# Main stage in steps of 1024 columns, rings of two places, residual from the resident x

## The edit

QB, the blocks of a step, goes from 4 to 8: two steps a tile, 1024 columns an instruction. e_hi and e_lo get two places in place of four (adjT keeps four), so `round_e` of step n now waits for the matmuls two steps back. `round_e` and `rest_e` run one step ahead in place of two, `mask_e` two in place of three. The copies of x that were loaded anew for the residual (x_res) go; the residual reads the x that stays in SBUF. xT_hi, xT_lo and a_prod of the first stage share space with e_hi, e_lo and e_full. The coefficients, bias and attention of a tile are all added in the first step of the next tile, its residual in the second step of the tile after. moments gets four places.

```diff
-    QB = 4
+    QB = 8
...
-        e_hi = sb("e_hi", [P, 4, QB * P], F32R)
-        e_lo = sb("e_lo", [P, 4, QB * P], F32R)
-        x_res = sb("x_res", [P, 2, D])
+        e_hi = sb("e_hi", [P, 2, QB * P], F32R)
+        e_lo = sb("e_lo", [P, 2, QB * P], F32R)
+        xT_hi = e_hi[:, 1].rearrange("p (t d) -> p t d", t=PRO)
+        xT_lo = e_lo[:, 1].rearrange("p (t d) -> p t d", t=PRO)
+        a_prod = e_full[:, 0].rearrange("p (c d) -> p c d", d=D)
...
             def round_e(it, n):
                 act.wait_ge(e_ready, BODY * it + n + 1)
-                if not (isinstance(it, int) and BODY * it + n < 4):
-                    act.wait_ge(mm_done, BODY * it + n - 3)
-                nc.scalar.copy(e_hi[:, n % 4], e_full[:, n % 2]).then_inc(e_hi_ready, 1)
+                if not (isinstance(it, int) and BODY * it + n < 2):
+                    act.wait_ge(mm_done, BODY * it + n - 1)
+                nc.scalar.copy(e_hi[:, n % 2], e_full[:, n % 2]).then_inc(e_hi_ready, 1)
...
             take_y(PRO_TURNS - 1, PRO - 1)
-            copy_adjT(0, 2)
             scale_node(PRO_TURNS - 1, PRO - 1)
...
             round_e(0, 0)
-            for j in range(TILES - 2 - FIRST, TILES - 2):
-                first_exponential(0, j)
-            round_e(0, 1)
-            for j in range(TILES - 2, TILES):
+            for j in range(TILES - 2 - FIRST, TILES):
                 first_exponential(0, j)
...
             def step(it, n):                       # ScalarE
-                if exists(it, n + 3) and n % 2 == 1:
-                    copy_adjT(it, n + 3)
-                if exists(it, n + 2):
-                    round_e(it, n + 2)
-                if exists(it, n + QPG):
-                    exponentiate(it, n // QPG + 1, n % QPG)
-                tile, k = n // QPT, n % QPT
-                if k == 0 and tile > 1:
-                    tanh_z(it, tile - 2)
-                if k == 0 and tile > 0:
-                    tanh_gates(it, tile - 1)
-                if k == 2 and tile > 0:
-                    scale_g(it, tile - 1)
+                tile, k = n // QPT, n % QPT
+                if k == 1 and tile > 1:
+                    tanh_z(it, tile - 2)
+                if exists(it, n + 1):
+                    round_e(it, n + 1)
+                if k == 0 and tile > 0:
+                    tanh_gates(it, tile - 1)
+                    scale_g(it, tile - 1)
+                if exists(it, n + QPG):
+                    exponentiate(it, n // QPG + 1, n % QPG)
+                if exists(it, n + 3) and n % 2 == 1:
+                    copy_adjT(it, n + 3)
...
             def step(it, n):                       # VectorE
-                if exists(it, n + 3):
-                    mask_e(it, n + 3)
-                if exists(it, n + 2):
-                    rest_e(it, n + 2)
-                if exists(it, n + 4) and n % 2 == 1:
-                    copy_adjT(it, n + 4)
-                tile, k = n // QPT, n % QPT
-                if k == 1 and tile > 0:
-                    make_gates(it, tile - 1)
-                if k == 1 and tile > 1:
-                    add_residual(it, tile - 2)
-                if k == 2 and tile > 0:
-                    make_coef(it, tile - 1)
-                if k == 3 and tile > 0:
-                    add_bias(it, tile - 1)
-                    add_attention(it, tile - 1)
-                if k == 3:
+                tile, k = n // QPT, n % QPT
+                if k == 0 and tile > 0:
+                    make_coef(it, tile - 1)
+                if exists(it, n + 1):
+                    rest_e(it, n + 1)
+                if k == 0 and tile > 0:
+                    make_gates(it, tile - 1)
+                if exists(it, n + 2):
+                    mask_e(it, n + 2)
+                if k == 0 and tile > 0:
+                    combine(it, tile - 1)
+                    add_bias(it, tile - 1)
+                    add_attention(it, tile - 1)
+                if k == 1 and tile > 1:
+                    add_residual(it, tile - 2)
+                if exists(it, n + 4) and n % 2 == 1:
+                    copy_adjT(it, n + 4)
+                if k == 1:
                     add_logits(it, tile)
```

More of the change, by code:

```diff
@@ L92, in gnn_layer @@
         ones_row = sb("ones_row", [1, P])
-        a_prod = sb("a_prod", [P, 2 * KC, D])
         bias_row = sb("bias_row", [P, D])
@@ L96, in gnn_layer @@
         x_in = sb("x_in", [P, PAIRS, 2, D])
-        xT_hi = sb("xT_hi", [P, PRO, D], F32R)
-        xT_lo = sb("xT_lo", [P, PRO, D], F32R)
         score_n99 = sb("score_n99", [P, TILES, 2])
@@ L118, in gnn_layer @@
         stats = sb("stats", [P, 2, 6])
-        moments = sb("moments", [P, 2, 2])
+        moments = sb("moments", [P, BODY_TILES, 2])
         rstd = sb("rstd", [P, 2, 1])
@@ L136, in gnn_layer @@
         turned = [sem(f"turned{i}") for i in range(2)]
-        xres_loaded = [sem(f"xres_loaded{i}") for i in range(2)]
         stored = [sem(f"stored{i}") for i in range(BODY_TILES)]
@@ L208, in gnn_layer @@
         x_pairs = x.rearrange("(n s p) d -> n p s d", s=2, p=P)
-        x_rows = x.rearrange("(t p) d -> t p d", p=P)
         adj_rows = adj.rearrange("(t p) j -> t p j", p=P)
@@ L257, in _ @@
             nc.sync.dma_start(gate_bias[:, 1:2], bb.partition_broadcast(P)).then_inc(biases_in, 16)
-            for s in range(2):
-                nc.sync.dma_start(x_res[:, s], x_rows[s]).then_inc(xres_loaded[s], 16)
             def turn_adj(it, s):
@@ L278, in store_row @@
                 nc.sync.dma_start(out_rows[t], row[:, s]).then_inc(stored[s], 16)
-            def load_x_res(t, s):
-                nc.sync.dma_start(x_res[:, s % 2], x_rows[t]).then_inc(xres_loaded[s % 2], 16)
             with sp.Fori(0, TURNS - 1) as it:
@@ L286, in _ @@
                     store_row(BODY_TILES * it + s, s)
-                    load_x_res(BODY_TILES * it + s + 2, s)
             for s in range(BODY_TILES):
                 store_row(TILES - BODY_TILES + s, s)
-                if s < BODY_TILES - 2:
-                    load_x_res(TILES - BODY_TILES + s + 2, s)
             for s in range(BODY_TILES):
@@ L313, in load_adj, with deviation @@
                 nc.gpsimd.dma_start(adj_in[:, s % 2], adj_rows[t]).then_inc(adj_loaded[s % 2], 16)
-            def deviation(t, slot):
+            def deviation(t, slot, t_slot):
                 pool.wait_ge(mom_ready, t + 1)
-                nc.gpsimd.tensor_tensor(rstd[:, slot], moments[:, slot, 1:2], norm_consts[:, 0:1],
+                nc.gpsimd.tensor_tensor(rstd[:, slot], moments[:, t_slot, 1:2], norm_consts[:, 0:1],
                                         ALU.add).then_inc(var_ready, 1)
@@ L325, in normalise @@
                 slot = s % 2
-                deviation(t, slot)
+                deviation(t, slot, s)
                 pool.wait_ge(rstd_ready, t + 1)
                 pool.sem_inc(rstd_seen, 1)
-                nc.gpsimd.tensor_scalar(row[:, s], row[:, s], moments[:, slot, 0:1], rstd[:, slot],
+                nc.gpsimd.tensor_scalar(row[:, s], row[:, s], moments[:, s, 0:1], rstd[:, slot],
                                         ALU.subtract, ALU.mult).then_inc(out_ready, 1)
@@ L355, in _ @@
                 normalise(TILES - BODY_TILES + s, s)
-            deviation(TILES - 1, (TILES - 1) % 2)
+            deviation(TILES - 1, (TILES - 1) % 2, (TILES - 1) % BODY_TILES)
         @block.tensor
@@ L469, in multiply_e @@
                     j = q * QB + b
-                    blk = e_hi[:, n % 4, b * P:(b + 1) * P]
+                    blk = e_hi[:, n % 2, b * P:(b + 1) * P]
                     nc.tensor.matmul(ps_e[:, 0:D + 4], blk, h[:, j, HI_PASS], start=(j == 0), stop=False)
@@ L476, in multiply_e @@
                     j = q * QB + b
-                    last = nc.tensor.matmul(ps_e[:, 0:D + 4], e_lo[:, n % 4, b * P:(b + 1) * P], h[:, j, HI_PASS],
+                    last = nc.tensor.matmul(ps_e[:, 0:D + 4], e_lo[:, n % 2, b * P:(b + 1) * P], h[:, j, HI_PASS],
                                             start=False, stop=(j == TILES - 1))
@@ L579, in exponentiate @@
                 start = (BODY_TILES * P) * it + GT * P * grp
-                for j in (2 * pair, 2 * pair + 1):
+                for j in range(4 * pair, 4 * pair + 4):
                     last = nc.scalar.activation(expo[:, grp % 2, j], sl_row[:, bass.ds(start, GT * P)], ACT.Exp,
                                                 bias=score_n99[:, j, 1:2])
-                last.then_inc(expo_ready, 2)
+                last.then_inc(expo_ready, 4)
             def copy_adjT(it, n):
@@ L640, in step @@
             def step(it, n):
+                tile, k = n // QPT, n % QPT
[8 more added lines that the diff above has]
+                    exponentiate(it, n // QPG + 1, n % QPG)
                 if exists(it, n + 3) and n % 2 == 1:
                     copy_adjT(it, n + 3)
-                if exists(it, n + 2):
-                    round_e(it, n + 2)
-                if exists(it, n + QPG):
```

(54 more changed lines are left out.)

## The computation

```python
h = x @ W_sa
scores = (h @ a_sa[0, :D])[:, None] + (h @ a_sa[0, D:])[None, :]
e = jnp.where(adj != 0, jnp.exp(-leaky_relu(scores, 0.01)), 0.0)
x_a = (e / (e.sum(axis=1, keepdims=True) + 1e-5)) @ h
x_b = adj @ (x @ W_gcnb) + b_gcnb
attn_a = sigmoid(concat([adj @ x, x], 1) @ Wa.T + ba)
attn_b = sigmoid(concat([adj @ x, x], 1) @ Wb.T + bb)
out = layernorm(x + sigmoid(attn_a * x_a + attn_b * x_b))
```

## The kernel as it stood

| | before |
|---|---|
| median of 3 runs | 201.03 us (199.33 to 201.38) |
| profiled execution, its own time | 199.97 us |
| profiled execution, span | 198.3 us |
| PE busy | 188.6 us (95%) |
| DVE busy | 164.1 us (83%) |
| ACT busy | 143.1 us (72%) |
| POOL busy | 61.6 us (31%) |
| granted PE clock, mean | 0.989 |

### One profiled run, no edit

The page is one execution under the profiler, slowest core; times in us unless marked ns, Lnnn a source line. Parts: engine busy times, 40 slices in busy tenths (PEclk is TensorE's granted clock), DMA queues, the critical chain, the costliest instruction groups (busy, mean ns, idle before and its releaser), DMA issues.

```text
span 198.3 us, 4829 instructions
## 1 busy us (share of the span) xinstructions
PE 188.6 (95%) x1527; PEld 186.0 (94%) x1527; DVE 164.1 (83%) x451; ACT 143.1 (72%) x343; POOL 61.6 (31%) x77
## 2 busy tenths in 40 slices
PE   5999999899999999999999999999999999999960
PEld 4699999899999999999999999999999999999960
DVE  0747888888999899978899999998999999999652
ACT  2357999999998777768687778877787878553210
POOL 1500100011003333434243525270707081516331
PEclk9999999999999999999999999999999999999995
DMA  6999992058932439486967396949684858611011
GB/s 173 337 210 196 136 159 45 0 107 213 160 57 52 91 72 178 89 136 150 168 140 138 68 163 148 158 101 171 144 158 93 181 110 156 119 42 32 26 53 53
DMA packets 43552, 24.70 MB, mean 125 GB/s; under 512 B 34553, under 2 KB 41361, under 8 KB 43538
## 3 DMA queue, kind: packets, MB, share of 16 engines
q1 hardware_dynamic: 40514, 14.82, 35.1%
q0 software_dynamic: 2480, 9.18, 26.7%
q10 hardware_dynamic: 544, 0.52, 0.8%
HBM read 22.42 MB, written 2.11 MB: 124 GB/s over the span
## 4 chain that ended last, share of the span: by engine, by line
PE 92%; DVE 2%; DMA 2%; ACT 1%; issue 0%; POOLq 0%; POOL 0%; DVEq 0%
PE acc_e L477 16%; PE acc_e L471 15%; PE acc_e L472 15%; PE acc_g L454 15%; PE acc_g L457 14%; PE acc_g L390 6%; PE acc_e L390 5%; PE tr L369 2%; DMA x_in<-in_x_dram 2%; PE acc_g L452 1%; PE acc_e L407 1%; PE acc_g L397 1%; ACT h L531 0%; POOLq L76 0%; DVE e_full L744 0%
## 5 line engine op out<-in xcount | busy, mean ns | idle before, releaser
L454 PE MATMUL acc_g<-y,adjT 128*128 128x260 f32 x256 | 64.6, 283 | 0.0
L471 PE MATMUL acc_e<-h,e_hi 128*128 128x260 f32 x256 | 63.7, 282 | 0.0
L472 PE MATMUL acc_e<-h,e_hi 128*128 128x256 f32 x256 | 63.7, 281 | 0.0
L457 PE MATMUL acc_g<-y,adjT 128*128 128x256 f32 x240 | 60.0, 281 | 0.0
L599 ACT CAST e_hi<-e_full 128x512 fp32r<-128x512 f32 x64 | 39.6, 619 | 21.9 <-PE acc_e L477 17.3
L581 ACT ACTIVATE expo<-sl_row,score_n 128x256 f32 (+1 forms) x112 | 50.8, 500 | 0.0
L744 DVE SCALAR_TENSOR_TENSOR e_full<-adjT,expo 128x512 f32<-128x512 f32 x64 | 44.3, 694 | 6.7 <-ACT adjT L592 2.0
L454 PEld LDWEIGHTS acc_g<-y,adjT 128*128 128x128 f32 x256 | 48.2, 188 | 0.0
L472 PEld LDWEIGHTS acc_e<-h,e_hi 128*128 128x128 f32 x256 | 48.2, 188 | 0.0
L471 PEld LDWEIGHTS acc_e<-h,e_hi 128*128 128x128 f32 x256 | 48.2, 188 | 0.0
L762 DVE TENSOR_TENSOR e_lo<-e_full,e_hi 128x512 fp32r<-128x512 f32 x64 | 45.2, 706 | 0.9 <-ACT e_hi L599 0.7
(11 more groups left out here) (82 smaller groups left out, 247.8 us busy)
## 6 DMA issues: line engine op xcount, KB each, us to landing
adj_in<-in_adj_dram POOLq DMA_DIRECT2D x16, 512.0 KB, 6.7
x_in<-in_x_dram SPq DMA_DIRECT2D x8, 256.0 KB, 5.1
x_res<-in_x_dram SPq DMA_DIRECT2D x16, 128.0 KB, 5.7
out_dram<-row SPq DMA_DIRECT2D x16, 128.0 KB, 1.8
sl_row<-sl_dram POOLq DMA_DIRECT2D x1, 768.0 KB, 4.9
w_raw<-in_L_gnn_W_gcnb_dram ACTq DMA_DIRECT2D x1, 256.0 KB, 4.0
w_raw<-in_L_gnn_W_sa_dram ACTq DMA_DIRECT2D x1, 256.0 KB, 4.1
adj_turned<-adj_in SPq DMA_TRANSPOSE x16, 4.3
```

The source lines that it names most:

```text
L454: last = nc.tensor.matmul(ps_g[:, 0:D + 4], blk, y[:, j, HI_PASS], start=(j == 0), stop=(j == TILES - 1))
L457: last = nc.tensor.matmul(ps_g[:, FEAT], blk, y[:, j, LO_PASS], start=False, stop=False, skip_group_check=True)
L471: nc.tensor.matmul(ps_e[:, 0:D + 4], blk, h[:, j, HI_PASS], start=(j == 0), stop=False)
L472: nc.tensor.matmul(ps_e[:, FEAT], blk, h[:, j, LO_PASS], start=False, stop=False, skip_group_check=True)
```

## Expected

The prediction took TensorE to bound the main stage, with its matmuls unchanged and the other engines' savings off the path. Its terms summed as 201.0 + 0.1; it forecast 201.0 us, range 199.4 to 203.5.

## Timing with the edit

Run time went up by 17.0%.

| | before | after |
|---|---|---|
| median | 200.65 us (199.33 to 201.38, 4 runs) | 235.06 us (233.40 to 240.43, 4 runs) |
| profiled execution, its own time | 199.97 us | 233.40 us |
| span | 198.3 us | 231.7 us |
| PE busy | 188.6 us (95%) | 197.3 us (85%) |
| DVE busy | 164.1 us (83%) | 155.6 us (67%) |

The ratio is 1.1696, with a 95% interval of 1.1592 to 1.1801: the change makes the kernel 34 us slower. The longest execution of the changed kernel, 240.43 us, is a slow run, over 2% longer than the other three, and the ratio leaves it out. VectorE and ScalarE have less to do, as forecast; TensorE, which never stopped in the main stage, now does.

What follows compares the result with a forecast made beforehand.

Steps and rivals of the forecast that it cites:

- TensorE bounds the main stage: Main stage: TensorE busy throughout; eight-block steps take 4.7 us each, 150 us for 32 steps, the same as before.
- The rings of e_hi and e_lo: Main stage, two places: cast, rest and next mask take at most 4.0 us, inside a step's 4.7 us; worth 0 us.
- Less work on VectorE and ScalarE: Main stage: doubled instructions pay their fixed part half as often, giving VectorE some air, but none of it on the path.
- The start of the stage: TensorE's wait for the last h: longer mask and copy delay it about 1 us, eight more matmuls cover 0.9; 0 to +0.3 us.
- the end: After TensorE is done, about 6.6 us: the same chain of small operations, 0 us.
- The way to slower: A tile's first step: scaling, bias and attention chained behind the rest; half a microsecond at each of 16 tiles gives 209 us.

## Looking back

### Why the prediction was wrong

It forecast 201.0 us, no change; measured were 235.06 us against 200.65, 1.17 times as long (interval 1.159 to 1.180).

**Main cause.** The residual of tile t gives the moments that GpSimd normalises its rows with. GpSimd issues the load of adj for tile t+5 only after it has normalised tile t, and the sync engine issues that tile's transpose only after the store of tile t; the transposed blocks are then cast. The old program left two tiles of TensorE's time (18.8 us) between the residual of tile t and the cast of tile t+5; the change leaves one (9.4 us), because the cast is issued ahead in steps that are twice as long, and the residual comes later in its tile. From the moments over normalising, load and transpose to the cast it takes 13.8 us. So a loop through the DMA sets the pace, 24.1 us for two tiles in the trace, where TensorE needs 18.8. Issuing both transfers one place earlier, and nothing else, gave 203.96 us in place of 235.06. The loop can slow the old kernel too: with GpSimd's load alone issued one place later, and nothing of the change, it took 287.98 us.

**TensorE bounds the main stage: true before, and the step that failed after.** The prediction read a fully busy TensorE as a bound that holds as long as the arithmetic of the other engines fits into a step. It counted the busy times of VectorE and ScalarE and left the transfers out, a term put at nothing without a reason. The trace of before had the number: from the moments of a tile to the cast of the tile loaded behind them it took 15.4 us of the 18.8 that the program left, and the cast already waited 0.49 us for its transpose. There was little to give away, the change took 9.4 us, and a full TensorE hid it.

**The rings of e_hi and e_lo, cut from four places to two, hold and cost 0 us: held.** The instructions between two uses of a place, the cast of e to its rounded part, the rest and the next mask, measured 1.04, 1.23 and 1.22 us, 3.5 us together, inside the 4.7 us of a step. With the transfers issued earlier and the rings left at two places, the kernel took 1.9% more than the old one (interval 1.5 to 2.4%), which bounds what the rings can cost.

**Less work on VectorE and ScalarE is not on the path: held.** They lost 8.5 and 7.4 us of busy time; with the transfers issued earlier they had as little to do (155.8 and 136.3 us), and the kernel was still not faster than the old one.

**The start of the stage, 0 to +0.3 us, and the end, 0 us: small, as said.** TensorE waits 0.46 us for the last h in place of 0.73, and after its last matmul there are 7.0 us to the end in place of 6.6.

**The way to slower: the right place on TensorE, the wrong cause.** The prediction named the chain behind the rest of a tile's first step, for which TensorE waits, and put it at half a microsecond at each of 16 tiles, 8 us. In the waits TensorE does stand for that scaled accumulator, 24.7 us in all. But this was the last link of the loop: with both transfers issued earlier, the same wait was 2.4 us, while ScalarE's wait for transposes fell from 44.7 to 0.5 us. The old kernel with its load one place later stands for the same accumulator, 59.7 us, with the old order of the gates. With the residual put into the first step of a tile, so that the first step became longer, the kernel took 219.85 us, less than the 235.06 of the change. The chain alone is worth at most the 1.9% (interval 1.5 to 2.4%) that is left with both transfers moved.

**What stays open.** Of the 9.4 us that the program lost, the cast took 7 (it stands three steps ahead of its use, and a step went from 2.35 to 4.7 us), and the residual 2.35 (it stands one step into its tile, in either kernel). What each is worth was not tried by itself: the run with the residual one step earlier moved it by 4.7 us, twice as far as the change had. Also open is how much of the last 1.9% is that chain.

### What to carry to other kernels

When a step is made longer, everything that is issued "so many steps ahead" moves in time: for every transfer, count the distance from the instruction it is queued behind to the one that needs it, in microseconds before and after (here 18.8 and 9.4), and set it against the path's duration in the trace (15.4 and 13.8). Look for loops that run through the program order of an engine that is mostly idle (here GpSimd and the sync engine), also where the diff does not touch it. The engine that stops, and the instruction that releases it, need not be the cause: follow the chain until it returns to itself.

### What the runs showed of the hardware

Transfers that run side by side cost each other time. The transpose of a tile took 4.28 us in the changed kernel, and 9.99 us where the load alone was issued earlier and a 512 KB load ran beside it. The load took 6.6 us (median) beside a 128 KB store and 5.2 us where the store came behind the transpose, and 5.2 us too in the old kernel with its load one place later, where the store also came behind. Load and transpose or store were issued by different engines, GpSimd and the sync engine. The Trainium skill, DMA: Bandwidth & Descriptors, section "Issuing engines are not separate DMA queues", says that transfers started by the scalar, sync or gpsimd engine run on the same 16 DMA engines and interleave; these numbers agree.

The stops cost clock as well. Windows of the changed kernel around its longest stop of TensorE, 8 us (stretch and its us, busy us and instructions of PE, PEld, DVE, ACT and POOL, granted clock, DMA share, GB/s):

```profile
81.00:82.00 1.00, 1.00 (x11) 1.00 (x10) 0.00 (x0) 0.00 (x0) 0.47 (x1) 1.00 0.85 159
...
86.00:88.00 2.00, 0.00 (x0) 0.00 (x0) 1.36 (x6) 1.63 (x2) 0.00 (x0) 0.50 0.80 176
...
92.00:94.00 2.00, 2.00 (x11) 2.00 (x11) 0.88 (x1) 2.00 (x5) 0.00 (x0) 0.50 0.56 123
...
96.00:98.00 2.00, 2.00 (x19) 2.00 (x19) 1.48 (x6) 0.16 (x1) 1.21 (x2) 1.00 0.00 0
```

TensorE came back to work at 90.3 us with a granted clock of 0.50 (1.2 GHz of 2.4), with 11 matmuls in 2 us; after working without a break it had 1.00 again from 96 us on, with 19 in 2 us. The stop of 2.4 us at 112 us left the clock at 1.00. Over the whole span, with the same 1527 matmul records, TensorE is busy 197.3 us in place of 188.6, so 8.7 us of the loss show as longer busy time and 24.7 as stops. The turns of the loop are no longer where the clock is lower, though: from load to load of every second tile it is 24.1 us from 123.42 to 147.52 us, with the clock at 1.00 (120 to 160 us), and 24.1 us from 171.46 to 195.57 us, with 0.83 and 0.91 (160 to 180 and 180 to 200 us). There the slower matmuls fill time in which TensorE would else have waited.

Stops that came back every 24 us, in every second tile, looked like too few places in a ring. The Trainium skill, Perfetto Trace Analysis, section "Optimization Strategy", says that a gap repeating on the engine that should be saturated can mean that there isn't enough SBUF or PSUM for the next tile. Here it was not that: with every ring as it was, issuing the load and the transpose one place earlier took nearly all of the gaps away (24.7 to 2.4 us of TensorE's waits, 235.06 to 203.96 us).
